# The first five source-row gathers of each edge loop wait for 15 projection evictions instead of 20

## The edit

The wait of the first five source gathers is for 15 evictions of the layer, no longer for 20; the wait for 20 stands behind them, ahead of the target gathers.

```diff
                 pool.wait_ge(idx_ready, 1)
                 pool.wait_ge(src_written[l], TABLE)
-                pool.wait_ge(mm_used, 20 * l + 20)
+                pool.wait_ge(mm_used, 20 * l + 15)
                 for t in range(G):
                     gather_src(t)
+                pool.wait_ge(mm_used, 20 * l + 20)
                 pool.wait_ge(dst_written[l], TABLE + 16)
                 for t in range(G):
                     gather_dst(t)
```

## What the kernel has to compute

```python
def gatv2(x, src, dst, Ws, bs, Wd, bd, attn):
    H, D = attn.shape
    fs = (x @ Ws + bs).reshape(-1, H, D)
    fd = (x @ Wd + bd).reshape(-1, H, D)
    e = jax.nn.leaky_relu(fs[src] + fd[dst], 0.2)
    logits = jnp.einsum('ehd,hd->eh', e, attn)
    ...                                   # softmax over the edges of a target node
    out = jax.ops.segment_sum(alpha[:, :, None] * fs[src], dst, num_segments=N)
    return jax.nn.elu(out)
```

## Baseline

| | us |
|---|---|
| median of 3 runs | 1425.2 |
| lowest and highest run | 1421.56 and 1425.47 |
| the profiled execution, device time | 1419.24 |
| its span, first to last instruction | 1417.4 |
| first edge loop, first POOL gather to last scatter | 91 to 439 |
| second edge loop, the same | 654 to 1012 |

### One profiled run, no edit

The page is one execution under the profiler, slowest core; times in us unless marked ns, Lnnn a source line. Parts: engine busy times, 40 slices in busy tenths (PEclk is TensorE's granted clock), DMA queues, the critical chain, the costliest instruction groups (busy, mean ns, idle before and its releaser), DMA issues.

```text
span 1417.4 us, 15860 instructions
## 1 busy us (share of the span) xinstructions
PE 1029.6 (73%) x5499; PEld 859.4 (61%) x5499; DVE 943.6 (67%) x1678; ACT 564.3 (40%) x735; POOL 611.8 (43%) x581
## 2 busy tenths in 40 slices
PE   5956455556551677798999999618267998999982
PEld 5954333333330676797778787507245997888871
DVE  6539777777774787543544354475488655999993
ACT  3304333333331788310443434410033323777770
POOL 0026777777773000003777777787400000333330
PEclk9987877866676788899999999858687799999995
DMA  9855666666666641146777766858412126999986
GB/s 337 343 182 167 198 197 196 200 195 198 195 201 162 169 101 60 46 125 218 233 228 222 219 193 192 257 167 243 124 67 66 56 101 238 394 403 406 404 328 178
DMA packets 85033, 290.85 MB, mean 205 GB/s; under 512 B 15970, under 2 KB 37768, under 8 KB 84341
## 3 DMA queue, kind: packets, MB, share of 16 engines
q0 software_dynamic: 34656, 145.11, 33.7%
q1 hardware_dynamic: 46822, 130.71, 27.3%
q10 hardware_dynamic: 3488, 14.16, 2.5%
HBM read 258.31 MB, written 31.62 MB: 205 GB/s over the span
## 4 chain that ended last, share of the span: by engine, by line
POOL 33%; PE 29%; issue 12%; DVE 11%; DMA 9%; ACT 5%; SPq 1%; DVEq 0%; POOLq 0%; ACTq 0%
POOL dense_logits L582 12%; POOL ring_s L571 11%; POOL ring_d L577 9%; PE ps L1435 9%; PE ps L1436 9%; PE ps L1437 9%; DMA ring_d<-table_dst,dst_i 4%; ACT de L723 2%; DVE ring_s L997 1%; DVE stats L887 1%; DMA y_in<-y_rows 1%; DMA dl_b<-dense_logits 1%; DMA dl_a<-dense_logits 1%; PE ps L1526 1%; DVE tree L1098 1%
## 5 line engine op out<-in xcount | busy, mean ns | idle before, releaser
L997 DVE TENSOR_TENSOR ring_s<-ring_s,ring_d 128x776 f32<-128x776 f32 (+1 forms) x168 | 162.0, 964 | 256.9 <-DMA ring_d<-table_dst,dst_i 256.9
L571 POOL DMA_INDIRECT ring_s<-table_src,src_i x168 | 171.2, 1019 | 364.1 <-DVE fd_stage L926 301.6
L1491 PE MATMUL ps<-hot_s,hot_d 128*125 128x512 f16 (+1 forms) x840 | 181.4, 381 | 163.0 <-DVE hot_s L1004 162.8
L1491 PEld LDWEIGHTS ps<-hot_s,hot_d 128*125 128x125 f16 x840 | 114.2, 176 | 230.4 <-DVE hot_s L1004 173.2
L582 POOL DMA_INDIRECT dense_logits<-logits,cell_i x168 | 206.2, 1227 | 51.4 <-issue 50.9
L577 POOL DMA_INDIRECT ring_d<-table_dst,dst_i x168 | 163.9, 976 | 51.2 <-issue 51.2
L697 ACT ACTIVATE hot_d<-iota_h,dst_bias 128x626 f16<-128x626 f16 x84 | 68.6, 816 | 221.7 <-PE ps L1491 221.6
L1435 PE MATMUL ps<-wp,at 128*125 128x384 f32 x300 | 105.5, 352 | 10.9 <-DVE at L910 4.1
L609 POOL COPY gather_i<-lst 128x1 int32 (+1 forms) x16 | 7.4, 462 | 244.0 <-DVE lst L1355 149.0
L1436 PE MATMUL ps<-wp,at 128*125 128x384 f32 x300 | 104.1, 347 | 0.0
L1437 PE MATMUL ps<-wp,at 128*125 128x384 f32 x300 | 103.7, 346 | 0.0
(11 more groups left out here) (248 smaller groups left out, 2333.7 us busy)
## 6 DMA issues: line engine op xcount, KB each, us to landing
eraw<-in_moe_w_dram SPq DMA_DIRECT2D x50, 768.0 KB, 6.6
raw<-in_moe_w_dram SPq DMA_DIRECT2D x44, 768.0 KB, 7.3
dense_logits<-neg ACTq DMA_DIRECT2D x1, 12288.0 KB, 41.1
mix_w<-in_qkv_wT_dram SPq DMA_DIRECT2D x18, 384.0 KB, 6.3
dl_a<-dense_logits SPq DMA_DIRECT2D x2, 2187.5 KB
dl_b<-dense_logits SPq DMA_DIRECT2D x2, 2187.5 KB
y_in<-y_rows SPq DMA_DIRECT2D x5, 672.0 KB
ring_s<-table_src,src_i POOLq DMA_INDIRECT x168, 4.2
```

The source lines that it names most:

```text
L571: pool.indirect_dma_start(out=ring_s[:, j, 0:WL[l]], out_offset=None, in_=table_src[l], in_offset=bass.IndirectOffsetOnAxis(ap=src_i[:, t: ...
L997: dve.tensor_tensor(ring_s[:, j, 0:WL[l]], ring_s[:, j, 0:WL[l]], ring_d[:, j, 0:WL[l]], ALU.add).then_inc(z_ready[l], 1)
L1491: last = pe.matmul(ps[0:P, b, o:o + s1 - s0], hot_d[:, j, c * P:(c + 1) * P], hot_s[:, j, s0:s1], start=start and (n <= 5 or n == 9), stop ...
```

## Measured

Run time went down by 0.82%.

The changed kernel takes 1412.58 us (median of 6 runs, 1404.70 to 1414.86), the kernel before on the same chip 1425.34 (6 runs, 1420.39 to 1431.34). The ratio is 0.9918, with a 95% interval of 0.9889 to 0.9947: faster by 7.5 to 15.8 us. Lines behind the inserted one have moved by one: L926 is now L927, L997 is L998.

The account below looks back on a forecast made before the run. The prediction took the edge loops, bound by POOL issuing transfers, to start late; 5.3 us in the first layer plus 4.1 in the second made 9.4, so 1425.2 − 9.4 = 1415.8 us, range 1411 to 1421.5.

Parts of the forecast that it names:

- What bounds the kernel: Two edge loops bound by POOL issuing transfers; whatever the first edge tile gains, the loop's end gains.
- What the change removes: Ahead of each loop, five source gathers move beside PE's projections; uncovered they would cost 6.3 us a layer.
- the stores take the place of the wait: Rival: late `table_dst` stores keep target gathers from starting earlier; gain 4.6 or 2.1 us; chance of late stores 0.10.
- What is late next: Last `table_dst` store gates target gathers, landing 1.9 us after issue; they start 3.0 and 2.6 us earlier.
- How long the target gather takes: First target gather of each layer: 4.8 us in the first, 6.0 in the second, before 7.14 and 7.47.
- The sum: Earlier first edge tiles: 5.3 us in the first layer, 4.1 in the second, together 9.4; time 1415.8 us.
- Slower loops: Rival: both edge loops settle into a beat 0.12 us a tile worse, losing 20 us; 1436 us; chance 0.05.
- The gate moved by held-up evictions: Rival: gathers hold DVE's evictions up to 4.9 us a layer; 1425 us; chance 0.06, shared with nothing happening.
- the two-input rule: GpSimd and VectorE share a port pair as exclusive lock, which a vector instruction with two SBUF inputs asks for.
- The change does nothing: Rival: source tables are late, so the source gathers gain nothing; chance 0.06, shared with the gate moving.
- What would show it: Trace signs: source gathers near 75.4 and 638.3, target gathers 94.7 and 657.7, first tiles 99.7 and 658.6, evictions unmoved.
- Wrong in its ground if the loops get longer by what they start earlier: Failure sign for both edge loops, which were forecast to stay at 334 and 345 us.

Follow-up runs that it names:

- e3: The kernel before with the wait for 15 evictions in the first layer only, the second layer still at 20; ratio 0.9958 to the kernel before.
- e8: Changed kernel, but SP waits for the second layer's first edge tile before loading mixer weights and parameter rows; ratio 0.9911 to the kernel before.
- e11: As e8, and the first layer's two layer-norm row loads also wait for that layer's first edge tile; ratio 0.9898 to the kernel before.
- e4: The kernel before with the wait for 15 evictions in the second layer only, the first layer still at 20; ratio 0.9992 to the kernel before.
- e7: Kernel before, wait for 20 kept, its ten gathers issued in source-target pairs with the target-table wait after the first source gather; ratio 0.9963.
- e5: Changed kernel with the source gathers waiting for 18 evictions in place of 15; ratio 0.9963 to the kernel before.
- e2: The changed kernel, unedited, timed and profiled a second time; ratio 0.9939 to the kernel before.
- e1: The kernel before, unedited, timed and profiled again; ratio 1.0003.

## Review

### Why the prediction was right

**What bounds the kernel** was read rightly: what the first tiles gained came out at the end within the intervals, for the first layer alone (e3) and up to 12 us (e8, e11); for the second layer alone the times can't tell it (e4). e7 adds that POOL's entry into the loop must come earlier too, which in the changed kernel it does.

**What the change removes.** The source gathers started at 74.87 and 633.23, beside the projections, and the evictions kept their beat of 3.15 us. The part that was right only by the count of 15 is the cover: the prediction named PE's time as what hides the five gathers, looked for the price on DVE, and held the landings of the gathers against the target gathers, not against the stores that go out before them. The price is on the DMA engines. It is nothing with 15 and 4 to 5 us of store landing with 18, which gives most of the starts' gain back. That 15 was early enough for these engines to be empty when the last store came was luck. The prediction's rival "the stores take the place of the wait" was the right mechanism, at another gate than this one.

**What is late next.** The last store, as forecast, and 1.97 us from issue to landing against the 1.9 read from the output stores; the first target gather came 2.72 us behind the issue, where 2.74 was forecast. In the second layer it was 3.3 to 3.6, and 2.8 to 2.9 without the mixer weights and parameter rows queued behind the store (e8, e11), which the prediction counted for the gather but not for the store.

**How long the target gather takes.** To DVE's start, the 0.1 us included: first layer 4.4 to 4.6 us in place of 4.9. Second layer 6.4 to 7.0 in place of 6.1; the bounds of 4.3 and 7.47 held it, the choice of half way was short. The estimate of 2.9 us from the Trainium skill, "DMA: Bandwidth & Descriptors", section "Anatomy of one DMA — SWDGE (gpsimd) path", is not borne out: on quiet DMA engines it was 3.84 to 3.96 to DVE's start (e5, e8 to e11).

**The sum.** First layer 5.3 us forecast, 5.3 measured (14.80 less the mean 9.46 of the changed kernel, e2 and e3). Second layer 4.1 forecast, 2.9 measured (15.38 less 12.48, the mean of the changed kernel, e2 and e4). The 1.2 us between are the terms that were mis-sized: there the store took 0.5 to 0.8 us longer than forecast, the gather 0.3 to 0.9. Both hang on the loads behind the store, since with these held back (e8) both come out shorter. Together 8.2 us against 9.4 forecast, 8.7 and 11.7 timed. The median of 1412.58 lies in the range of 1411.0 to 1421.5 and 3.2 us below the forecast of 1415.8; the 8 us that the starts show lie within the intervals of both timings (7.5 to 15.8 us and 5.5 to 11.7), so the difference needs no cause.

**The rivals.** Slower loops: the two profiles of the changed kernel differ by 8 us in their loops (first profile and e2), those of the unchanged one by 2.5 (first profile and e1); the 20 us at which that rival was priced were never near. The gate moved by held-up evictions: from the fifteenth to the last eviction it is 15.76 to 15.77 us in the first layer and 15.69 to 15.70 in the second, in all thirteen profiles, whatever the gate, so it did not move. This does not try the two-input rule that the prediction sets beside that rival: an eviction reads one of its operands from PSUM (`ps`). "The change does nothing": no.

**What would show it.** The times named for the trace came within about 1 us in the first layer, and the first tile of the second 1.8 us late (660.39 for 658.6). "Wrong in its ground if the loops get longer by what they start earlier" was too strict a test for one pair of profiles: by it the first pair spoke against the prediction, and only further profiles showed that it was chance.

### What to carry to other kernels

Ahead of a loop, look at what its first iteration needs and get everything else out of the way: moving five transfers off the head of the queue, or pairing them so that only one stands ahead, gave a first tile within 1 us of the same time. Then look at when the engine that issues reaches the loop: with the pairs that was later, and cost the rest. When transfers are moved earlier, follow them to the point at which they land, and look for a store on a critical wait that they would meet there; an issuing engine that is free says nothing of the DMA engines. And when two profiles differ by a few us, measure the stage that was edited and repeat the rest before giving the difference a cause.

### What the runs showed of the hardware

A store of 112 and 13 rows of 3 KB landed 2.0 us after its last issue into idle DMA engines, and 6.4 to 7.0 us after it when five gathers of 128 rows had been issued in the 7 us before, though these sit in another engine's queue; for 1 us of that time the engines moved packets of the gathers alone. A gather of 128 rows of 3 KB started its consumer 3.8 to 4.0 us after POOL began with it on idle engines, 4.4 to 4.7 beside two parameter rows, and 6.4 to 7.0 beside six loads of 384 KB. POOL's total for the same 581 instructions was 8 us apart between two executions of one program (611.6 and 619.8).
